# Two attention layers on one core: output pieces of the first layer placed among the last transposes

## The edit

In steps 32 and 33 of each batch the pieces of output tile 0 and output tile 1 for pairs 0 and 1 are made, one behind the first mix and one behind the third mix of the step; behind the last mix only pair 2 is left ahead of item 6. The loads of x for the residual are issued at the beginning of steps 32 (tiles 0 and 1) and 33 (tile 2) and behind step 33 (tile 3), each still behind a wait for the turns that read its buffer.

```diff
                 for s in range(STEPS + LAG):
+                    if s == STEPS:
+                        residual(0)
+                        residual(1)
+                    if s == STEPS + 1:
+                        residual(2)
                     for g, n in items_at(s, last):
                         item(g, n)
...
-                for m in range(KT):
-                    residual(m)
+                residual(3)
                 if not last:
                     for n in FIRST[5:7]:
                         item(PAIRS, n)
...
                     if s < STEPS:
                         scores(s, 0)
+                    else:
+                        project_out(s - STEPS, [0])
                     turn_item(c, 1)
...
                     if s < STEPS:
                         scores(s, 1)
+                    else:
+                        project_out(s - STEPS, [1])
                     turn_item(c, 3)
...
                 if not last:
                     project(b, STEPS + LAG, PAIRS, FIRST[5])
                 for m in range(2):
-                    project_out(m, range(PAIRS - 1))
+                    project_out(m, range(2, PAIRS - 1))
                 if not last:
                     project(b, STEPS + LAG + 1, PAIRS, FIRST[6])
                 for m in range(2):
                     project_out(m, [PAIRS - 1])
```

## The computation

```python
n = _group_norm(x, gn_w, gn_b)
qkv = jnp.einsum('dc,bchw->bdhw', qkv_w, n).reshape(B, N_HEAD, 3 * hd, H, W)
q, k, v = jnp.split(qkv, 3, axis=2)
attn = jnp.einsum('bnchw,bncyx->bnhwyx', q, k) * scale
attn = jax.nn.softmax(attn.reshape(B, N_HEAD, H, W, H * W), axis=-1)
o = jnp.einsum('bnhwyx,bncyx->bnchw', attn, v).reshape(B, C, H, W)
o = jnp.einsum('dc,bchw->bdhw', out_w, o) + out_b[None, :, None, None]
return o + x
```

## Where the time went without the edit

| | before |
|---|---|
| median of 3 runs | 3438.24 us (3438.15 to 3438.86) |
| profiled execution, time | 3436.35 us |
| profiled execution, span | 3434.5 us |
| PE busy | 3369.2 us (98%) |
| DVE busy | 2064.8 us (60%) |
| ACT busy | 1832.9 us (53%) |
| POOL busy | 1096.3 us (32%) |
| granted clock | 0.997 |

### Profiler output for the unedited kernel

How to read it: one execution, slowest core, us unless ns; L and a number is a source line. 1 busy time by engine, 2 the same in 40 slices (tenths; PEclk the granted TensorE clock), 3 DMA queues, 4 the chain that set the end, 5 groups by cost and what they waited for, 6 DMA issues and landing times. The chain is left out here.

```text
span 3434.5 us, 59026 instructions
## 1 busy us (share of the span) xinstructions
PE 3369.2 (98%) x22656; PEld 3045.6 (89%) x22656; DVE 2064.8 (60%) x3485; ACT 1832.9 (53%) x3537; POOL 1096.3 (32%) x1044
## 2 busy tenths in 40 slices
PE   8999999999999999999999999999999999999999
PEld 5998898898898898899889889889998999989998
DVE  3786687587488488578668758743443434434333
ACT  2786588488488488578658848822222222222221
POOL 2345245245245244434524524512020220202200
PEclk9999999999999999999999999999999999999999
DMA  9333432533532533524343253331121211112101
GB/s 346 92 106 100 130 97 76 158 87 87 160 87 77 151 97 83 156 79 108 101 126 100 76 159 83 93 111 51 61 74 38 74 50 62 57 55 74 50 25 38
DMA packets 203191, 329.08 MB, mean 96 GB/s; under 512 B 23584, under 2 KB 154784, under 8 KB 200864
## 3 DMA queue, kind: packets, MB, share of 16 engines
q1 hardware_dynamic: 202912, 325.30, 31.8%
HBM read 178.41 MB, written 46.14 MB: 65 GB/s over the span
## 5 line engine op out<-in xcount | busy, mean ns | idle before, releaser
L1178 POOL TENSOR_SCALAR probs<-probs,inverse 128x1024 f32<-128x1024 f32 x512 | 575.5, 1125 | 1140.8 <-DVE inverse L1093 1140.8
L1097 DVE TENSOR_TENSOR pt_lo<-turn,pt_hi 128x512 fp32r<-128x512 f32 x1024 | 700.5, 685 | 72.6 <-ACT pt_hi L992 51.9
L984 ACT ACTIVATE probs<-slot,neg_max 128x1024 f32<-128x1024 f32 x512 | 569.6, 1113 | 206.5 <-DVE neg_max L1087 206.5
L992 ACT ACTIVATE pt_hi<-turn 128x512 fp32r<-128x512 f32 x1024 | 610.0, 596 | 127.7 <-PE turn L854 112.3
L854 PE MATMUL turn<-tables,probs 128*128 128x128 f32 x4096 | 619.4, 274 | 35.4 <-POOL probs L1178 19.3
L1087 DVE TENSOR_REDUCE neg_max<-slot 128x1 f32<-128x1024 f32 x512 | 619.1, 1211 | 1.2
L854 PEld LDWEIGHTS turn<-tables,probs 128*128 128x128 f32 x4096 | 485.3, 141 | 122.4 <-POOL probs L1178 28.2
L870 PE MATMUL mix<-pt_hi,vt 128*128 128x256 f32 x2048 | 494.1, 323 | 3.8 <-DVE pt_lo L1097 2.8
L870 PE MATMUL mix<-pt_lo,vt 128*128 128x256 f32 x2048 | 410.4, 281 | 0.0
L1690 POOL TENSOR_SCALAR probs<-probs,inverse 128x1024 f32<-128x1024 f32 x64 | 71.6, 1119 | 922.5 <-DVE inverse L1609 922.5
L870 PEld LDWEIGHTS mix<-pt_hi,vt 128*128 128x128 f32 x2048 | 309.3, 191 | 7.1 <-DVE pt_lo L1097 4.4
(11 more groups left out here) (160 smaller groups left out, 6765.5 us busy)
## 6 DMA issues: line engine op xcount, KB each, us to landing
q_both<-stage SPq DMA_DIRECT2D x496, 128.0 KB, 2.4
x_in<-x SPq DMA_DIRECT2D x88, 512.0 KB, 4.4
w_b<-w_split_dram SPq DMA_DIRECT2D x64, 512.0 KB, 4.2
w_a<-w_split_dram SPq DMA_DIRECT2D x64, 512.0 KB, 4.7
k_both<-stage SPq DMA_DIRECT2D x256, 64.0 KB, 2.0
x_in<-x SPq DMA_DIRECT2D x64, 256.0 KB, 4.0
probs<-x SPq DMA_DIRECT2D x32, 512.0 KB, 5.1
x<-probs SPq DMA_DIRECT2D x32, 512.0 KB, 5.5
```

The source lines that it names most:

```text
L984: nc.scalar.activation(probs[:, k, :], slot[:, r.slot(("S", i, e)), :], ACT.Exp, bias=neg_max[:, k:k + 1], accum_out=total[:, k:k + 1]).th ...
L992: nc.scalar.activation(pt_hi[:, a], turn[:, a % 2], ACT.Copy).then_inc(turn_hi, 1)
L1097: nc.vector.tensor_tensor(pt_lo[:, a], turn[:, a % 2], f(pt_hi[:, a]), ALU.subtract).then_inc(turn_lo, 1)
L1178: nc.gpsimd.tensor_scalar(probs[:, k, :], probs[:, k, :], inverse[:, k:k + 1], 1.0, ALU.mult, ALU.mult).then_inc(probs_ready, 1)
```

## A guess before measuring

TensorE, busy 98% of the span, was taken to bound the kernel. The sum was 3438.2 - 14.4 (waits filled) + 2.1 (given back) = 3426 us, range 3421 to 3433; faster 0.85, same 0.11, slower 0.04.

## Timing with the edit

Change in run time: -0.37%.

The changed kernel takes 3425.02 us (median of 6 runs, 3424.2 to 3428.35), the kernel before 3438.57 us (6 runs). The ratio is 0.9963, 95% interval 0.9953 to 0.9973: faster by 13.6 us, and the interval reaches from 9 to 16 us. The profiled execution took 3424.2 us, its span is 3421.9 us, 12.6 us less than before.

What follows compares the result with a forecast made beforehand.

Steps and rivals of the forecast that it cites:

- The main cause: End of each batch: moved pieces fill TensorE's waits for split turned tiles; 14.4 us gained over eight batches.
- The idle time of a batch: Last two steps of a batch: 1.1 us shown, plus 0.17 for three waits and about 0.2 smaller: 1.8 us.
- Pieces longer than the waits fill them: Each of four pieces, 1.37 us, is longer than the wait beside it; nearly all of 1.8 us a batch goes.
- What is given back: Third output tile: item 6's split waits for item 5's copies, delaying the bank; 0.3 us a batch, seven times, 2 us.
- the earlier loads: The residual loads, issued earlier, go into quiet queues; no size was given.
- the way to slower: Four copies land 5.5 us after issue; third output tile waits 3.6 us in seven batches; about 3449 us; slower 0.04.

## Looking back

### Why the prediction was right

**The main cause.** TensorE bounds the kernel, and at the end of each batch, where no scores are left, it waited for ScalarE and VectorE to split turned tiles. Four pieces of output projection, 1.37 us each and due anyway, now stand beside those waits, and the waits are gone: 1.7 us in a middle batch and 2.3 us in the last, 14.2 us in the first layer, of which 2.4 us are given back. With the same four pieces in one block behind the last mix (the last product with v of the batch), beside no wait, the kernel took 3439.29 us where the kernel before took 3436.8 us in the same comparison, and waited 14.6 and 2.8 us for split tiles as before the change. So it is the place and not the earlier start. The median fell from 3438.57 to 3425.02 us; 3426 us was forecast.

**The idle time of a batch.** The prediction took 1.1 us of idle figures, added 0.17 us for each of three waits and 0.2 us for small ones, and counted 1.8 us. Batches without a new wait became 1.7 us shorter. That more is lost at a wait than its idle figure says held: 0.70 us between the starts beside 0.53 us shown.

**Pieces longer than the waits fill them.** Each piece takes 1.37 us, longer than the wait beside it, and nearly all idle time was counted as gone. This held: in steps 32 and 33 the profile shows no wait for a split tile any more. In batch 1 only the last mix, which has no piece beside it, still loses 0.15 us between starts, where it lost 0.50 us. For the last batch the same 1.8 us was assumed; it was 2.3 us, since no items of a next batch stand there and the waits were more. The total of 14.4 us was 14.2 us in the trace: 0.1 us too much in seven batches and 0.5 us too little in the last nearly cancel.

**What is given back.** Items 5 and 6 are two projections for the next batch that pass through one buffer, so the second can be split only when the four copies of the first have landed. The prediction expected item 6 to wait for this, with only 12 matmuls left between the items, and the wait to delay the addition that frees the bank of the third output tile: 0.3 us a batch, 2 us. The mechanism is in the trace, step by step, and the sum is 2.4 us. That the sum came so near is luck. The landing was estimated at 2 us behind the issue of the copies and took 1.4 us, so in four of seven batches nothing was lost; what was lost came from something that the prediction did not have, longer issues. Batches 1 to 3 lost 0.5, 1.2 and 0.7 us more than before the change, and the others nothing: there the four copies took 2.38 us to issue, in batches 1 to 3 2.97, 3.66 and 3.20 us, each time by the third issue of the four alone, which took 1.19, 1.88 and 1.41 us instead of 0.60 us. In each of these batches the trace has a packet of 16 KB in the DMA queue of kind `instruction` that begins 0.1 to 0.2 us ahead of that issue; in batches 4 to 7 such a packet begins 0.5 to 0.6 us ahead of the first copy, and all four issues are short. The two runs with the addition first and with the pieces in one block show the same pairing in the five batches in which a copy was issued late. Over the first layer of the execution after the change, 13 of the 22 copies from the buffer with an issue over 0.9 us have such a packet within them or up to 0.25 us ahead, and 11 of the 970 shorter ones. So the loading of instructions may well be the cause of these three, but it was not tested. That the addition stood behind item 6 was tested: with VectorE making it ahead of item 6, the bank was free in time in all seven batches. The kernel then took 3425.59 us, not less, as TensorE waited for the next batch's v weights instead, whose loads stand behind the later copies.

**The step that missed: the earlier loads.** The prediction said only that they go into quiet queues, and gave them no weight. They do nothing by themselves: with the loads of x moved alone the kernel took 3437.34 us beside 3436.8 us. But without them the pieces make the kernel slower: with the pieces moved and the loads left it took 3454.22 us, 17 us more than before. The 2 MB of loads then stand ahead of item 5's copies, item 6 starts 3.8 to 5.1 us after the last copy is issued instead of 1.5 us, and the third output tile loses 2.9 to 3.7 us in each of seven batches. Before the change 36 matmuls between the two items hid this: in batch 1 the last copy landed 4.9 us after its issue there too, and item 6 came 1.4 us later still. That was the way to slower of the prediction, which priced it at 3.6 us a batch and 3449 us. The new waits cost 20.6 us instead of 25 us, but it left out that behind such a wait the granted clock fell to half, with matmuls 0.43 us apart instead of 0.23 us, some 10 us more in six batches. It did not see that the loads, moved in the same change, are what keeps this from happening.

### What to carry to other kernels

Look for work that is due anyway and has no new input to wait for, and set it beside the waits of the engine that bounds the kernel; count the distance between starts, not the idle figure alone. Then list every pair of steps that the moved work used to keep apart, and ask what had that time to finish, DMAs first: here the room between two items shrank from 8.2 to 2.7 us, and without the loads' earlier issue their copies came too late in every batch. A wait taken away by reordering one engine must be followed to the next transfer in the queue before it is counted as won.

### What the runs showed of the hardware

With the pieces moved and the loads left, TensorE lost 2.9 to 3.7 us at the third output tile in each of seven batches. Its granted clock fell to 0.50 about then in six of them, for stretches in which 512-column matmuls started 0.43 us apart; in the seventh, with 3.3 us, it did not. After the losses of up to 1.37 us with the change it never did in the batches. The same wait can be followed by such a stretch or not: at the start of the second layer, whose code the runs share, the execution of the kernel before had one behind a wait of 2.3 us, at about 1.0 us, and the executions of the five other kernels, with the same wait, had none. The issue of one small DMA mostly took 0.60 us, but now and then 1.2 to 2 us, often beside a packet of the `instruction` queue, and four copies together took 2.38 to 3.66 us. Four copies of 64 KB landed 1.4 us after the end of their issue on a quiet queue, and 3.7 to 5.0 us after it behind 2 MB of loads.
